# A start-up section rewritten: products filled into all PSUM banks, the rotary step read from PSUM, heads moved one at a time

### What is the reference?

```python
def attention(x, w_down_q, w_down_kv, w_up_q, w_up_k, w_up_v, w_out, ln_scale, ln_bias):   # 16 heads of 64
    h = layernorm(x) * ln_scale + ln_bias
    c_q, c_kv = h @ w_down_q.T, h @ w_down_kv.T          # 128 wide each
    q, k, v = heads(c_q @ w_up_q.T), heads(c_kv @ w_up_k.T), heads(c_kv @ w_up_v.T)
    q, k = rope(q), rope(k)                              # even/odd pairs: e*cos - o*sin, e*sin + o*cos
    attn = softmax(einsum('bhqd,bhkd->bhqk', q, k) / sqrt(64))
    return merge(einsum('bhqk,bhkd->bhqd', attn, v)) @ w_out.T + x
x = layernorm(x + attention(x, ...))
h = silu(x @ w1.T * s1) * (x @ w2.T * s2)                # 1024 wide
h = gelu(h @ h1.T * sh1); h = gelu(h @ h2.T * sh2)
out = layernorm(x + h @ w3.T * s3)
```

### What was edited?

Only the prologue of the first sequence and what it hands over change; the body, the later sequences and the network stay. Each load has a semaphore of its own, and the table `cs` is loaded ahead of the k and v weights. ScalarE makes the high parts of the weights, GpSimd the low parts of k and v, VectorE that of q. The products of the prologue go to eight different banks (`ps_s`, `ps_t`, `ps_v`, `ps_m`), and VectorE multiplies three of the four units by cos and sin straight from PSUM. Units (0,0), (1,0) and (0,1) have a tile each for their rotation and their split: `rm`/`hl`, then `rm_0`/`hl_0` in unused parts of `ex` and `v_st`, then `rm_1`/`hl_1` in `at`. SyncE moves q and k of heads 0 and 1, then 2, then 3, with a semaphore per head on which the scores of that head wait; q of the second group follows. The second group's products are filled ahead of the first scores and no longer after them. Unit (1,1) still goes through `rq`, GpSimd and `hl`.

```diff
@@ -136,6 +136,7 @@
...
 QK_READS = 4 * GH
+HEAD_READS = 8
...
@@ -251,6 +252,9 @@
...
             raw = at
+            rm_0 = ex[:, 0].rearrange("p (k m) s -> p k m s", m=2)
+            hl_0 = v_st[:, 2:4, H // 2:H, :].rearrange("p e (a h) d -> p e a (h d)", a=2)
+            rm_1, hl_1 = at[:, 0:4, :].rearrange("p (k m) s -> p k m s", m=2), at[:, 4:8, :].rearrange("p (e a) s -> p e a s", e=2)
             ps_s = one.enter_context(nc.psum_tensor("ps_s", [P, TT, S], F32))
...
@@ -278,10 +282,10 @@
...
         ident_built = sem("ident_built")
-        w_loaded = sem("w_loaded")
+        loaded = {what: sem(f"{what}_loaded") for what in ("lnsb", "wdn", "cs", "wo")}
         up_loaded = [sem(f"up{i}_loaded") for i in range(3)]
         w_hi_done = sem("w_hi_done")
-        w_lo_done = sem("w_lo_done")
+        w_lo_done = [sem(f"w{i}_lo_done") for i in range(3)]
         xn_loaded = sem("xn_loaded")
...
@@ -294,6 +298,7 @@
...
         placed = [[sem(f"placed_{n}{s}") for s in range(2)] for n in "qk"]
+        head_placed = [sem(f"head{i}_placed") for i in range(GH)]
         s_ready = sem("s_ready")
...
@@ -364,6 +369,11 @@
...
+        def placed_by(b, g):
+            units = NG // 2 * b + (g // 2 + 1)
+            return 16 * QK_READS * units if g % 2 else 16 * QK_READS * units - 16 * QK_READS
         def multiply(eng, ops, b, w, e, g):
...
@@ -393,6 +403,19 @@
...
         def attention_sync(sp):
+            def move_head(w, slot, parts, j, signal):
+                for e in range(2):
+                    for half in range(2):
+                        r0 = 64 * half + 32 * e
+                        rows = parts[32 * j:32 * j + 32, e].rearrange("r a s -> r (a s)").bitcast(F32)
+                        if w == 0:
+                            sp.dma_start(q_st[r0:r0 + 32, slot, :].bitcast(F32),
+                                         rows[:, half * S:(half + 1) * S]).then_inc(signal, 16)
+                        else:
+                            sp.dma_start(k_st[r0:r0 + 32, slot].rearrange("r a s -> r (a s)").bitcast(F32),
+                                         rows).then_inc(signal, 16)
             def moves(b, w, g):
...
@@ -401,18 +424,8 @@
...
                     sp.wait_ge(s_ready, 2 * GH * (NG * b + g + 1) - 4 * GH)
-                s0 = GH * (g % 2)
                 for j in range(GH):
-                    for e in range(2):
-                        for half in range(2):
-                            r0 = 64 * half + 32 * e
-                            rows = hl[32 * j:32 * j + 32, e].rearrange("r a s -> r (a s)").bitcast(F32)
-                            if w == 0:
-                                sp.dma_start(q_st[r0:r0 + 32, s0 + j, :].bitcast(F32),
-                                             rows[:, half * S:(half + 1) * S]).then_inc(placed[w][g % 2], 16)
-                            else:
-                                sp.dma_start(k_st[r0:r0 + 32, s0 + j].rearrange("r a s -> r (a s)").bitcast(F32),
-                                             rows).then_inc(placed[w][g % 2], 16)
+                    move_head(w, GH * (g % 2) + j, hl, j, placed[w][g % 2])
...
@@ -422,18 +435,30 @@
...
                 sp.dma_start(xn[:], x_v[0]).then_inc(xn_loaded, 16)
-                sp.dma_start(lnsb[:], ln_sb).then_inc(w_loaded, 16)
-                sp.dma_start(wdn[:], w_dn.rearrange("(k p) n -> p k n", p=P)).then_inc(w_loaded, 16)
+                sp.dma_start(lnsb[:], ln_sb).then_inc(loaded["lnsb"], 16)
+                sp.dma_start(wdn[:], w_dn.rearrange("(k p) n -> p k n", p=P)).then_inc(loaded["wdn"], 16)
                 for i, w in enumerate((w_upq, w_upk, w_upv)):
                     sp.dma_start(raw[:, 2 * i:2 * i + 2, :], w.rearrange("p (a s) -> p a s", s=S)).then_inc(up_loaded[i], 16)
-                sp.dma_start(cs[:], rope).then_inc(w_loaded, 16)
-                sp.dma_start(wo[:], w_o.rearrange("(k p) n -> p k n", p=P)).then_inc(w_loaded, 16)
+                    if i == 0:
+                        sp.dma_start(cs[:], rope).then_inc(loaded["cs"], 16)
+                sp.dma_start(wo[:], w_o.rearrange("(k p) n -> p k n", p=P)).then_inc(loaded["wo"], 16)
                 load_xr(0)
...
                 load_xn(1)
-                for w, g in ((0, 0), (1, 0), (0, 1)):
-                    moves(0, w, g)
+                sp.wait_ge(rope_lo, 1)
+                move_head(0, 0, hl, 0, head_placed[0])
+                move_head(0, 1, hl, 1, head_placed[1])
+                sp.wait_ge(rope_lo, 2)
+                move_head(1, 0, hl_0, 0, head_placed[0])
+                move_head(1, 1, hl_0, 1, head_placed[1])
+                for j in (2, 3):
+                    move_head(0, j, hl, j, head_placed[j])
+                    move_head(1, j, hl_0, j, head_placed[j])
+                sp.wait_ge(rope_lo, 3)
+                for j in range(GH):
+                    move_head(0, GH + j, hl_1, j, placed[0][1])
...
@@ -519,17 +544,20 @@
...
                 before[0] = (b, key)
+                fill(b, key, ps_m[:])
+            def fill(b, key, ps):
                 what = key[0]
@@ -547,37 +575,39 @@
...
+                if pair == 0 and isinstance(b, int) and b == 0 and g == 0:
+                    pe.wait_ge(head_placed[h], 16 * HEAD_READS)
+                elif pair == 0 and h % GH == 0:
                     for w in range(2):
-                        pe.wait_ge(placed[w][g % 2], 16 * QK_READS * (NG // 2 * b + (g // 2 + 1)))
+                        pe.wait_ge(placed[w][g % 2], placed_by(b, g))
                 if h > 0:
...
@@ -618,18 +648,32 @@
...
                 pe.wait_ge(ident_built, 2)
-                for key in PROLOGUE:
-                    if key == ("c", 0):
-                        pe.wait_ge(w_loaded, 64)
-                    if key == PROLOGUE[DT + 2]:
-                        pe.wait_ge(w_lo_done, 3)
-                    misc(0, key)
+                fill(0, ("hT", 0), ps_s[:, 0, :])
+                fill(0, ("hT", 1), ps_s[:, 1, :])
+                pe.wait_ge(loaded["wdn"], 16)
+                fill(0, ("c", 0), ps_s[:, 2, :])
+                fill(0, ("c", 1), ps_s[:, 3, :])
+                pe.wait_ge(w_lo_done[0], 1)
+                fill(0, ("qk", 0, 0, 0), ps_t[:, 0, :])
+                fill(0, ("qk", 0, 1, 0), ps_t[:, 1, :])
+                pe.wait_ge(w_lo_done[1], 1)
+                fill(0, ("qk", 1, 0, 0), ps_v[:])
+                fill(0, ("qk", 1, 1, 0), ps_m[:])
+                pe.wait_ge(w_lo_done[2], 1)
+                for t in range(TT):
+                    fill(0, ("v", t, 0), ps_s[:, t, :])
+                pe.wait_ge(rope_mul, 4)
+                fill(0, ("qk", 0, 0, 1), ps_t[:, 0, :])
+                fill(0, ("qk", 0, 1, 1), ps_t[:, 1, :])
+                fill(0, ("qk", 1, 0, 1), ps_v[:])
+                fill(0, ("qk", 1, 1, 1), ps_m[:])
+                pe.wait_ge(done["v"], TT)
+                pe.wait_ge(loaded["wo"], 16)
                 scores(0, 0, 0)
                 scores(0, 0, 1)
-                for key in PROLOGUE_LATE:
-                    misc(0, key)
+                before[0] = (0, ("qk", 1, 1, 1))
...
@@ -708,10 +752,13 @@
...
-                if w == 1:
-                    act.wait_ge(placed[0][g % 2], 16 * QK_READS * (NG // 2 * b + (g // 2 + 1)))
+                if isinstance(b, int) and b == 0 and (w, g) == (1, 1):
+                    for j in range(GH):
+                        act.wait_ge(head_placed[j], 16 * HEAD_READS)
+                elif w == 1:
+                    act.wait_ge(placed[0][g % 2], placed_by(b, g))
                 elif g > 0:
-                    act.wait_ge(placed[1][(g - 1) % 2], 16 * QK_READS * (NG // 2 * b + ((g - 1) // 2 + 1)))
+                    act.wait_ge(placed[1][(g - 1) % 2], placed_by(b, g - 1))
                 elif not isinstance(b, int) or b > 0:
...
@@ -739,17 +786,31 @@
...
             def prologue():
-                for key in PROLOGUE:
-                    misc(0, key)
-                    if key[0] == "qk" and key[2] == 1:
-                        rope_his(0, key[1], key[3])
+                for i, (hi, scale) in enumerate(((wqk_hi[:, 0], DH ** -0.5), (wqk_hi[:, 1], 1.0), (wv_hi[:], 1.0))):
+                    act.wait_ge(up_loaded[i], 16)
+                    nc.scalar.activation(hi, raw[:, 2 * i:2 * i + 2, :].rearrange("p a s -> p (a s)"), ACT.Copy,
+                                         scale=scale).then_inc(w_hi_done, 1)
+                for i in range(2):
+                    act.wait_ge(ready["c"], i + 1)
+                    nc.scalar.activation(c_hi[:, i, :], ps_s[:, 2 + i, :], ACT.Copy).then_inc(c_hi_done, 1)
+                act.wait_ge(rope_add, 1)
+                nc.scalar.activation(hl[:, :, 0, :], rm[:, 0:2, :], ACT.Copy).then_inc(rope_hi, 1)
+                for t in range(TT):
+                    if t == 2:
+                        act.wait_ge(rope_add, 2)
+                        nc.scalar.activation(hl_0[:, :, 0, :], rm_0[:, 0], ACT.Copy).then_inc(rope_hi, 1)
```

(105 more changed lines are left out.)

### What did one profiled run look like?

How to read it: one execution, slowest core, us unless ns; L and a number is a source line. 1 busy time by engine, 2 the same in 40 slices (tenths; PEclk the granted TensorE clock), 3 DMA queues, 4 the chain that set the end, 5 groups by cost and what they waited for, 6 DMA issues and landing times.

```text
span 1874.3 us, 28843 instructions
## 1 busy us (share of the span) xinstructions
PE 1732.6 (92%) x8513; PEld 1385.8 (74%) x8513; DVE 1209.8 (65%) x2087; ACT 1232.2 (66%) x2497; POOL 699.3 (37%) x498
## 2 busy tenths in 40 slices
PE   3489989999999999999999997999999999999997
PEld 1367867777777777776776875888888888888886
DVE  4378789789789789789789778633342424334242
ACT  1379878878888888888878887634443544445342
POOL 0266656666666666666666662000000000000000
PEclk9889999999999999999999999999999999999999
DMA  3454544554554554544544545500000000000000
GB/s 123 105 113 99 134 111 107 136 125 107 143 116 109 144 112 112 146 107 115 148 102 114 143 98 144 242 17 0 23 1 23 22 0 22 0 22 3 20 12 13
DMA packets 72323, 160.93 MB, mean 86 GB/s; under 512 B 18576, under 2 KB 32144, under 8 KB 70544
## 3 DMA queue, kind: packets, MB, share of 16 engines
q1 hardware_dynamic: 72208, 159.74, 33.0%
HBM read 50.61 MB, written 19.92 MB: 38 GB/s over the span
## 4 chain that ended last, share of the span: by engine, by line
PE 55%; POOL 12%; issue 12%; DVE 11%; SPq 4%; ACT 3%; DMA 2%; DVEq 0%; POOLq 0%; ACTq 0%
PE bank L1108 31%; PE ps_s L589 5%; PE ps_t L602 4%; PE bank_y L1108 3%; DVE pt_lo L808 3%; POOL hl L392 3%; PE ps_v L615 3%; POOL rm L376 3%; SPq L411 3%; PE ps_v L616 2%; PE ps_m L550 2%; PE ps_m L563 2%; DVE negmax L802 2%; POOL ua L971 2%; POOL rm L375 2%
## 5 line engine op out<-in xcount | busy, mean ns | idle before, releaser
L808 DVE TENSOR_TENSOR pt_lo<-ps_t,pt_hi 128x512 fp32r<-128x512 f32 x512 | 337.0, 684 | 56.3 <-ACT pt_hi L697 54.6
L688 ACT ACTIVATE ex<-ps_s,negmax 128x512 f32<-128x512 f32 x512 | 348.8, 695 | 35.5 <-DVE negmax L802 34.8
L802 DVE TENSOR_REDUCE negmax<-ps_s 128x2 f32<-128x1024 f32 x256 | 311.2, 1216 | 78.4 <-PE ps_s L589 67.6
L697 ACT ACTIVATE pt_hi<-ps_t 128x512 fp32r<-128x512 f32 x512 | 293.4, 600 | 61.1 <-PE ps_t L602 47.4
L602 PE MATMUL ps_t<-ident,ex 128*128 128x128 f32 x2048 | 294.6, 274 | 21.3 <-DVE pt_lo L808 20.9
L602 PEld LDWEIGHTS ps_t<-ident,ex 128*128 128x128 f32 x2048 | 246.9, 141 | 80.6 <-DVE pt_lo L808 33.4
L589 PE MATMUL ps_s<-k_st,q_st 128*128 128x512 f32 x1024 | 295.1, 411 | 4.1 <-DMA k_st<-hl 4.1
L615 PE MATMUL ps_v<-pt_hi,v_st 128*128 128x512 f32 x512 | 238.8, 466 | 39.3 <-DVE pt_lo L808 37.4
L1214 ACT ACTIVATE whole<-bank,sc 128x512 f32<-128x512 f32 x128 | 88.1, 688 | 249.7 <-PE bank L1108 249.6
L1108 PE MATMUL bank<-act_b,w_r 128*128 128x512 f32 x1024 | 233.4, 389 | 0.0
L1108 PE MATMUL bank<-act_a,w_r 128*128 128x512 f32 x1024 | 233.4, 389 | 0.0
(11 more groups left out here) (106 smaller groups left out, 2482.6 us busy)
## 6 DMA issues: line engine op xcount, KB each, us to landing
k_st<-hl SPq DMA_DIRECT2D x512, 128.0 KB, 2.4
q_st<-hl SPq DMA_DIRECT2D x512, 64.0 KB, 2.0
w_dram<-wf SPq DMA_DIRECT2D x8, 1408.0 KB, 6.4
xn<-wf SPq DMA_DIRECT2D x16, 512.0 KB, 3.9
w_r<-w_dram SPq DMA_DIRECT2D x2, 4096.0 KB, 16.0
xn<-x SPq DMA_DIRECT2D x8, 512.0 KB, 6.9
xr<-x SPq DMA_DIRECT2D x8, 512.0 KB, 4.5
x_dram<-xr SPq DMA_DIRECT2D x8, 512.0 KB, 3.0
```

The costliest lines, as they stand in the source:

```text
L688: nc.scalar.activation(ex[:, h % 2, t, :], ps_s[:, t, :], ACT.Exp, bias=negmax[:, h % 2, t:t + 1], accum_out=rsum[:, h, t:t + 1]).then_inc ...
L697: nc.scalar.activation(pt_hi[:, kt % 2, :], ps_t[:, kt % 2, :], ACT.Copy).then_inc(pt_hi_done, 1)
L802: nc.vector.tensor_reduce(negmax[:, h % 2, 2 * pair:2 * pair + 2], ps_s[:, 2 * pair:2 * pair + 2, :], AX.X, ALU.max, negate=True).then_inc ...
L808: nc.vector.tensor_tensor(pt_lo[:, kt % 2, :], ps_t[:, kt % 2, :], pt_hi[:, kt % 2, :].bitcast(F32), ALU.subtract).then_inc(pt_lo_done, 1)
```

### What were the times without the change?

| what | before |
|---|---|
| time, median of 3 runs (lowest to highest) | 1870.92 us (1869.51 to 1874.4) |
| the profiled execution: time, span | 1876.09 us, 1874.3 us |
| mean granted TensorE clock | 0.989 of full speed |
| busy: TensorE matmul (PE) | 1732.6 us, 92% |
| busy: ScalarE (ACT), VectorE (DVE), GpSimd (POOL) | 66%, 65%, 37% |
| the chain of work that ended last, by engine | PE 55%, POOL 12%, issue 12%, DVE 11%, SyncE's queue 4%, ACT 3%, DMA 2% |

### Faster or slower?

Faster: a run takes 1.6% less time than it did.

The changed kernel takes 1841.77 us in the median (1839.64 to 1845.31) against 1872.1 us for the kernel before beside it: a ratio of 0.984, 95% interval 0.9818 to 0.9862, or 30 us less (26 to 34). This is 1.6% and clear of chance. The spans of the two profiled executions are 1874.3 and 1838.2 us; the mean granted clock is 0.989 and 0.987, and TensorE's matmuls are busy 1732.6 and 1721.1 us.

A forecast was written before the change was run, and what follows sets the result against it. Prologue bound by a serial chain through one PSUM bank and one split tile, not engine throughput. Leads of 24 us at the scores, then 34 and about 31, some lost, were summed to 33 us saved: 1838 us, range 1830 to 1848.

The forecast's parts named there:

- The time and the sum: Whole kernel: 33 us saved in sum, for 1838 us, within 1830 to 1848; faster was given 0.95.
- leads of 34 and 31 us: ScalarE's wait at 89.64 us, for heads 2 and 3, 34 us earlier; k of the second group placed about 31 us earlier.
- Nothing is bound by an engine's throughput where the change acts: Prologue: a serial chain through one PSUM bank and one split tile, not engine throughput, sets when the body starts.
- A microsecond won ahead of the body should stay won: Steady part behind the prologue, TensorE busiest, is left alone, so time saved before it should last to the end.
- 24 us at the first scores: First scores of the prologue: start near 41 us instead of 64.98, 24 us saved.
- K of the second group is placed about 31 us earlier, and some of the lead is lost there: Second group's k moves: placed about 31 us earlier, with some lead lost waiting for single moves.
- The size of the start: Way to q's first split: down projections of 3.8 us back to back, c ending at 22 us, split at 31, 8 earlier.
- The clock: Whole kernel: denser start lowers granted clock 0.989 by two points, 1732.6 us of TensorE work grow 36, for 1874; slower 0.02.

### Why was the prediction right, and which of its steps were not?

**The time and the sum.** 1838 us were forecast, within 1830 to 1848, and 1841.77 measured; the forecast saving of 33 us stands against 30 us (26 to 34) in the time, and against 32.4 us in the timeline where ScalarE writes the high part of q of the third group, the wait that sets the pace. Part of this match is luck. The 33 us were chosen between leads of 34 and 31 us, and the forecast did not add up the queue's issue time as far as that wait. From the first move at 31 us, as it had it, 43.0 us of issue would have ended at 74.0, 29.5 us earlier than before (an estimate from both figures); the first move came 3.4 us sooner than that, and the lead became 32.9.

**Main cause.** The kernel is faster because SyncE, which alone issues the moves of q and k into their stacked layout, begins earlier and then never waits. Its 65 DMAs (64 moves of the first two groups of heads and a store among them) take 0.65 us each to issue, on average. Before, they ran from 38.45 to 103.53 us with 23.1 us of gaps; now from 27.65 to 70.62 with 0.3 us. The last issue ends 32.9 us earlier, and 32.4 us earlier ScalarE writes q of the third group into the tile that those moves read. With the waits at the start put back alone (on the loads, and of each product on the eviction of the one before, up to the first split) the first move came at 37.98 us, and that write at 84.40 instead of 74.07. With the old order of the moves, the one split tile and the second group behind the first scores put back together, 21.6 us of gaps were back and the write came at 96.32. These 10.3 and 22.3 us make 32.6, against the lead of 32.4. From that write to the end of the first sequence's attention all eight kernels that were run take 211 to 215 us.

**"Nothing is bound by an engine's throughput where the change acts": wrong for the kernel after.** It holds for the kernel before, where the gaps were waits in a chain. After the change the issuing queue itself is full for 43 us. With sixteen further moves on the queue, which held up nothing by their data, there were 10.44 us more of issue, the write came 10.7 us later, and the time was 8.6 us longer by the ratio. The Trainium skill (Perfetto Trace Analysis, What "DMA-bound" means) names the issuing engine's row, solid with DMA slices, as one of the forms of a DMA bound; the trace agrees, with 42.6 us of issue in 43.0.

**"A microsecond won ahead of the body should stay won", with 24 us at the first scores: the step that failed.** The lead there was 27.9 us, and 35.9 at the body's first transposes, but it is not what is carried. With the moves put back to all of q, then all of k (and the low part of q of the second group made ahead of the maxima of the first scores), the first scores came at 51.19 us where the changed kernel has 37.11, and the ratio to the kernel before was 0.9837 against 0.984: no difference that can be told, and the write came 3.4 us later, 1.3 of them from a first move that was later in that run. Moving head by head starts the body earlier, and the body then waits for the last moves: 6.36 us in the changed kernel, nothing in that run. The lead of 38.6 us at ScalarE's first wait shrank to 32.4 at its next, at k of the second group. That some of the lead would be lost there was forecast; that it would be lost to issue, and how much, was not.

**"K of the second group is placed about 31 us earlier, and some of the lead is lost there": right, and the term that counted.** Its last move is issued 32.9 us earlier and lands 31.3 us earlier: issued right behind a store of 1408 KB, its pieces took 5.3 us to land in the median, where they had taken 2.4.

**The size of the start: 3.4 us too small.** The first move, put at 31 us, came at 27.65. The second down projection was split 1.8 us after the first (17.14 and 18.96 us in ScalarE's rows) where 3.8 us were reckoned, and q's products took 0.39 to 0.47 us each where they had taken 0.63 to 0.79. TensorE's rate had risen within the one run of down projections (its weight loads took 0.34 us up to 16.89 us and 0.19 from 17.47 on), which was not in the forecast. The waits taken away were the right ones: with them put back the first move came at 37.98 us, and at 38.45 before.

**The clock** was the way named for a slower end, by a mean granted clock two points lower. In the profiled executions it went from 0.989 to 0.987 and matmul busy time from 1732.6 to 1721.1 us; it took nothing back that can be told. Nor does this mean follow the time: two executions of the kernel before with 0.975 and 0.989 took 1875.67 and 1877.01 us.

**What stays open.** The time alone does not resolve the parts below some 5 us. With the waits at the start put back it rose by 6.7 us by the ratio, where the timeline shows 10.3; with the order of the moves put back it did not rise, where the timeline shows 3.4. With eight moves issued by ScalarE the time fell by 3.7 us, which is not clear of chance: the write came only 1.8 us earlier, and a gap of 2.1 us had opened in front of q of the second group. What the store ahead of k of the second group costs was not tested by moving it.

### What carries over to other kernels?

Before a start-up is shortened, find the last thing in it that the steady part waits for, and add up what lies ahead of that on one queue: here 65 DMAs at 0.65 us made 43 us on one queue. Give the queue its work early and without gaps (a tile for each unit, the next unit's products ahead of the current one's consumer); getting the first consumer to start sooner is worth little if it then meets the same last transfer. Here 14 us at the first scores were 3.4 us at that wait. Leads at early points of a timeline are to be followed to the next wait before they are summed.

### What did the runs show of the hardware?

TensorE's three-part products ran at two rates. Its rows before (28 to 38 us) and after (20 to 27 us):

```profile
28.84 0.76 PE L550 MATMUL ps_m<-c_hi,wqk_hi 128*128 128x512 f32 x1 [1.58 <-DVE c_lo L852]
29.41 0.63 PE L550 MATMUL ps_m<-c_hi,wqk_lo 128*128 128x512 f32 x1
29.83 0.63 PE L550 MATMUL ps_m<-c_lo,wqk_hi 128*128 128x512 f32 x1
```

```profile
20.42 0.47 PE L578 MATMUL ps_t<-c_hi,wqk_hi 128*128 128x512 f32 x1 [1.50 <-DVE c_lo L972]
20.73 0.40 PE L578 MATMUL ps_t<-c_hi,wqk_lo 128*128 128x512 f32 x1
20.96 0.39 PE L578 MATMUL ps_t<-c_lo,wqk_hi 128*128 128x512 f32 x1
```

Before, with two down projections of 3.8 us and 2.35 us of idle time between them, the second and third start 0.42 us apart; after, with 5.57 us of down projections in one run, 0.23 us. The view by windows shows a granted clock of 1.00 for both stretches, so that column does not show the difference. With the waits at the start put back, the second and third part of q's first product started 0.23 us apart and those of the next, behind 1.45 us of idle time, 0.43 us. The Trainium skill (TensorE: Matmul & The Clock Gate, the section "Wait — 56ns, not 53.3ns?") has starts of 512 columns 426.7 ns apart at 1.2 GHz and 215.7 ns at 2.4 GHz; the two spacings of the traces, 0.42 and 0.23 us, lie near these.

Issuing from a second engine saved issue time and cost landing time: with ScalarE issuing eight moves beside SyncE, the median from issue to landing of the first group's k rose from 2.4 to 3.6 us. The Trainium skill (DMA: Bandwidth & Descriptors, Issuing engines are not separate DMA queues) says that DMAs from different engines share the same 16 DMA engines, and that issuing from several saves only the time to initiate them, usually small beside the DMA itself. The longer landings fit the sharing; here the initiating was not small, 0.63 us for a piece that lands in 2.0 to 2.4 us. Landings of neighbouring pieces overlap and issues of one queue do not, so in the row of 65 the issue was the larger part, 43 us.

Moves issued right behind a large store landed later. In the four kernels that issue k of the second group within 0.1 us behind the issue of a store of 1408 KB, its pieces took 4.8 to 5.4 us to land in the median; in the four in which SyncE stands idle for 4.3 to 5.3 us between the two, 2.4 us.
